# Attention and feed-forward in one kernel: row maxima and the turning of their first half moved to later steps, a projection moved to an earlier one, the last rows normalised after the next rows' moments

## Chip, cores and metric

The kernel runs on one core of one Trainium2 chip. The metric is the device time of one execution in microseconds (us); the profile adds one traced execution, in which "span" is the time from the core's first to its last instruction.

## What is computed

The input is 16 sequences of 512 rows of 256 numbers. Each goes through attention of 16 heads of 16 dimensions with a linear position bias, a residual and a layer norm, then a gated feed-forward (256 to 1024 to 256), a residual and a layer norm:

```python
q, k, v = split_heads(x @ Wq + bq), split_heads(x @ Wk + bk), split_heads(x @ Wv + bv)
scores = jnp.einsum('bhqd,bhkd->bhqk', q, k) * scale + slopes * (key_position - query_position)
x = layernorm(x + (softmax(scores) @ v, heads joined) @ Wo + bo)
probs = softmax(x @ Wr.T)
y = (gelu(x @ W1[7] + b1[7]) @ W2[7] + b2[7]) * probs[:, 7:8]
out = layernorm(x + y)
```

## The kernel before

Everything is in float32 accuracy: each operand is split into a high and a low part, and a projection is three matmuls for each 128 rows of its contraction.

**Slots and steps.** Attention runs in 17 slots, s = -1 to 15, each a written-out list of 64 steps (`STEPS`). In slot s TensorE (PE) forms the scores of sequence s for the exponential, one head and 128 keys a step (L622, into two banks `ps_exp` in turn). ScalarE (ACT) takes the exponential (L880), and every fourth step PE multiplies four results with the values (L632, `ps_pv`). Heads 0 to 7 are used in steps 0 to 31, heads 8 to 15 in steps 32 to 63; the two halves are called f = 0 and f = 1.

**Row maxima.** Before its exponentials, a sequence's scores are formed once the other way round (L651, `ps_max`) and VectorE (DVE) takes their maxima (L1035). There are 32 such pairs, one in every even step. `MAX_FROM` = 14 says that pair 0 of sequence s + 1 is in step 14 of slot s; pairs 0 to 24 are then in slot s, and pairs 25 to 31 in steps 0 to 12 of slot s + 1. Slot -1 has only the pairs of sequence 0 (25 of them), slot 15 only the last seven. PE may run two pairs ahead of DVE.

**Turning the maxima ("nm").** When all 16 pairs of a half are reduced, PE turns them by four small matmuls (L715), ACT copies the high part (L943), DVE forms the low part (L1066, `m_parts`), and SyncE (SP) issues four small DMAs (`maxima`, L445) that write them as extra rows of `qs`. The first exponential's matmul of a half waits for these DMAs (`m_landed`): half 0 at step 0 of the next slot, half 1 at step 32. The list `USES` places the other uses of one shared bank `ps_side`: the values ("v"), the output projection ("wo"), the turnings ("nm") and the four projections of sequence s + 2 ("proj" 0 to 3: q and k of half 0, q and k of half 1). A projection is filled in two parts, four steps apart; at its step ACT (L930) and DVE (L1042) read it.

**SP's queue.** SP issues nearly all DMAs in one fixed order. `save` writes a projection's two parts to DRAM (2 DMAs of 256 KB, L433). `load` brings them back into the layout of the score matmuls: six DMAs of 128 KB, each into 16 partitions, for q, and six for k (L390). `move` gathers the context (5 small DMAs, L459 and L461) once ACT has kept it (`keep_context`, L885, steps 3, 19, 35, 51). The second half of a slot's order is: `save` k of half 0; `load` q of half 0; `maxima` of half 0; `move` 2; `load` k of half 0; `save` q of half 1.

**Feed-forward.** Sixteen more slots (`f_slot`) follow, one for each sequence. For each of four blocks of 128 rows DVE runs `epilogue` (L1169 to L1182: bias, gate and residual, statistics, moments), GpSimd (POOL) forms the inverse deviation (L1352, L1354), and DVE normalises (L1190; in the last slot `f_normalise_last`, L1198, block by block, each stored by its own DMA, L595). Slot 15 of the attention also splits the feed-forward's weights on DVE (`split_weight`, L1079 to L1088, behind steps 13, 16, 37 and 41).

Of the kernel before, what the change touches and what calls it, by code (L numbers as in the profile page):

```python
# [12 lines left out]
BATCH, SEQ, DIM = 16, 512, 256  # L13
# [25 lines left out]


STEPS = 64
MAX_FROM = 14

USES = ((7, "v", 0), (15, "v", 1), (19, "wo", 0), (23, "nm", 1), (31, "proj", 0),
        (35, "wo", 1), (43, "proj", 1), (47, "nm", 0), (55, "proj", 2), (63, "proj", 3),
        (3, "wr", 0), (7, "yt", 0), (11, "yt", 1))

IN_PARTS = ("proj", "v")
# [23 lines left out]
FIRST, LAST = -1, BATCH - 1  # L72
# [11 lines left out]
EPILOGUE_BEHIND = (3, 5, 7)  # L84


def within(s, lo, hi):

    return lo <= s <= hi
# [49 lines left out]
def layers(nc, io, y1, out, q_parts_dram, k_parts_dram, rows_dram, inv_dram):  # L139
    with ExitStack() as ctx:  # L140
# [224 lines left out]
        def has_a(s):  # L365
            return within(s, -1, BATCH - 3)
# [28 lines left out]
        def _(sync):  # L395
# [39 lines left out]
            def load(a, e, f, columns=range(PAIRS // CH), signal=None, which=(0, 1)):  # L435
                for k in which:
                    load_stack(sync, k, a, e, f, columns, signal)

            def maxima(s, e, f):

                sync.wait_ge(side_read, used(s, "nm", f))
                for odd in range(2):
                    for part in range(2):
                        row = HALF * odd + ROW_MAX + part
                        sync.dma_start(qs[e][row:row + 1, 4 * f:4 * f + 4, :].bitcast(F32),  # L445
                                       m_parts[f][4 * odd:4 * odd + 4, part:part + 1, :].bitcast(F32)).then_inc(m_landed[f], 16)
# [47 lines left out]
            def slot(s, e):  # L494
                more = within(s, 0, BATCH - 2)
                if has_a(s - 1):
                    save(s + 1, 1, 1)
                if has_w(s):
                    move(s - 1, GROUPS - 1)
                if more:  # L500

                    wait(sync, exp_full, s * STEPS)
                    load(s + 1, 1 - e, 1, which=(0,))
                if has_o(s - 1):
                    keep(s - 3)
                if has_w(s):
                    store_reciprocals(s - 1)
                if has_e(s):
                    move(s, 0)
                    maxima(s, e, 1)  # L510
                if more:
                    load(s + 1, 1 - e, 1, which=(1,))
                if has_a(s):
                    sync.wait_ge(xt_low, s * 2 + 6)
                    if s + 3 < BATCH:
                        sync.dma_start(xt[:], xt_view[s + 3]).then_inc(x_in, 16)
                if has_w(s):
                    widen(s - 1)
                if has_a(s):
                    save(s + 2, 0, 0)  # L520
                if has_e(s):
                    move(s, 1)
                if s == BATCH - 2:
                    load_feed_forward()
                if has_w(s):
                    if has_o(s):
                        sync.wait_ge(side_read, used(s, "wo", 1))
                    sync.dma_start(x_res[:], x_view[s - 1]).then_inc(xres_in, 16)
                if has_a(s):
                    save(s + 2, 0, 1)  # L530

                    wait(sync, exp_full, s * STEPS + STEPS // 2)
                    if s != FIRST:
                        load(s + 2, e, 0, which=(0,))
                if within(s, -1, BATCH - 2):
                    maxima(s, 1 - e, 0)
                if has_e(s):
                    move(s, 2)
                if has_a(s):
                    load(s + 2, e, 0, which=(0, 1) if s == FIRST else (1,))  # L540
                    save(s + 2, 1, 0)
                if s == BATCH - 2:
                    load_first_rows()

# [465 lines left out]
        def _(dve):  # L1010
# [201 lines left out]
            def f_slot(s, e, has_n, has_f):  # L1212
# [20 lines left out]
                for i in range(HC):  # L1233
                    if has_n:
                        dve.wait_ge(f1_act, count(n * HC + i + 1))
                        nc.vector.tensor_copy(h_hi[1 - e][:, i, :], act_out[:, i % 4, :]).then_inc(h_high, 1)  # L1236
                        if i % 2:
                            dve.wait_ge(h_high, count(n * HC + i + 1))
                            nc.vector.tensor_tensor(h_lo[1 - e][:, i, :], act_out[:, i % 4, :], h_hi[1 - e][:, i, :].bitcast(F32),  # L1239
                                                    ALU.subtract).then_inc(h_low[1], 1)  # L1240
                    for kind, j, at in reads_behind(s, i):
                        read(kind, j, at, 0)
                    if begin and i == 3:
                        invert(BATCH - 1)
                    if begin and i == 6:
                        statistics(0, BATCH)
                        statistics(1, BATCH)
                    if begin and i == 7:
                        means(0, BATCH - 2)
                        means(1, BATCH - 2)  # L1250
                    if first and i == 1:
                        normalise(0, BATCH - 2)
                    if first and i == 3:
                        normalise(1, BATCH - 2)
                    if first and i == 5:
                        statistics(0, BATCH + 1)
                        statistics(1, BATCH + 1)
                    if first and i == 6:
                        means(0, BATCH - 1)
                        means(1, BATCH - 1)  # L1260
                    if has_n and i == HC - 1:
                        dve.wait_ge(r_full, count(n + 1))
                        nc.vector.tensor_reduce(logits[:].rearrange("p t (x a) -> p t x a", a=1), ps_r.rearrange("p t k x -> p t x k"), AX_X,
                                                ALU.add).then_inc(r_step, 1)
                        dve.wait_ge(r_step, count(n * 6 + 1))
                        nc.vector.tensor_reduce(column(top[:]), logits[:], AX_X, ALU.max).then_inc(r_step, 1)
                        dve.wait_ge(r_step, count(n * 6 + 2))
                        nc.vector.tensor_tensor(shifted[:], logits[:], column(top[:]).to_broadcast([P, TILES, EXPERTS]),
                                                ALU.subtract).then_inc(r_step, 1)
                    if has_f and i in EPILOGUE_BEHIND:  # L1270
                        if not has_n:
                            f_normalise_last(EPILOGUE_BEHIND.index(i))
                        epilogue(s, e, EPILOGUE_BEHIND.index(i) + 1)
                if first:
                    normalise(0, BATCH - 1)
                    normalise(1, BATCH - 1)
# [138 lines left out]
```

## Time and profile before

| | |
|---|---|
| median of 3 runs | 1327.34 us (1327.32 to 1327.86) |
| the profiled execution | 1328.92 us, span 1327.1 us |
| busy: PE | 1280.0 us (96%) |
| busy: DVE | 1035.7 us (78%) |
| busy: ACT | 840.2 us (63%) |
| busy: POOL | 248.5 us (19%) |
| mean granted TensorE clock | 0.982 of full speed |
| mean DMA rate | 120 GB/s |

The attention takes the first two thirds of the span, the feed-forward the rest. Busy shares are means over stages with different limits. A row of the timeline gives start, duration, engine, line, operation, tiles, shapes and count, and in square brackets how long the engine was idle before it and what ended that.

### The profile page before, as it was taken

Reading aid. Unit: us, or ns where it says so; the run is one execution under the profiler, and the core shown is the slowest. Engines: PE = TensorE matmul, PEld = TensorE weight load, DVE = VectorE, ACT = ScalarE, POOL = GpSimd, SP = SyncE. Lnnn points to the kernel's source line nnn. Section 1 sums busy time; section 2 is a strip of 40 time slices with the busy share of each in tenths; the row PEclk is TensorE's granted clock in tenths of the full one; section 3 lists DMA queues with packets and bytes.
Section 4 is the critical chain, followed back from the end, with each engine's and each line's share of the span. In section 5 each row is a group of like instructions: output and inputs, shape, how many; then the busy total and the mean of one; then the engine's idle time right before and its main releaser. Section 6 shows DMA issues by size and latency. Waiting matters only on the chain.

```text
span 1327.1 us, 23184 instructions
## 1 busy us (share of the span) xinstructions
PE 1280.0 (96%) x8071; PEld 754.3 (57%) x8071; DVE 1035.7 (78%) x1537; ACT 840.2 (63%) x1491; POOL 248.5 (19%) x207
## 2 busy tenths in 40 slices
PE   4899999999999999999999999898999999999997
PEld 3434343444444444444434444346899999999996
DVE  5878888888889888888898888854956656656655
ACT  2178888787787887877878878776333333333331
POOL 0000102112021021120210211213422222222222
PEclk8699999999999999999999999999999999999999
DMA  7856758758677677686766865723121211211220
GB/s 205 137 120 129 155 107 186 157 114 191 127 163 148 128 185 153 121 192 128 161 150 122 182 147 116 197 63 86 47 84 48 91 51 47 78 64 47 64 79 32
DMA packets 119108, 159.30 MB, mean 120 GB/s; under 512 B 20536, under 2 KB 64968, under 8 KB 118984
## 3 DMA queue, kind: packets, MB, share of 16 engines
q1 hardware_dynamic: 117968, 156.64, 51.8%
q10 hardware_dynamic: 1056, 1.57, 0.7%
q8 instruction: 48, 0.79, 0.3%
q14 instruction: 36, 0.29, 0.1%
HBM read 97.34 MB, written 50.99 MB: 112 GB/s over the span
## 4 chain that ended last, share of the span: by engine, by line
PE 89%; DVE 6%; ACT 2%; DMA 1%; issue 1%; POOL 0%; ACTq 0%; SPq 0%; POOLq 0%; DVEq 0%
PE ps_exp L622 19%; PE ps_pv L632 18%; PE ps_max L812 13%; PE ps_max L835 13%; PE ps_max L651 7%; PE ps_side L680 4%; PE ps_side L608 4%; DVE mx L1035 3%; PE ps_side L609 2%; PE ps_side L610 2%; PE ps_side L682 2%; PE ps_side L681 2%; PE ps_side L715 1%; PE ps_pv L793 1%; PE ps_exp L778 1%
## 5 line engine op out<-in xcount | busy, mean ns | idle before, releaser
L1035 DVE TENSOR_REDUCE mx<-ps_max 128x2 f32<-128x1024 f32 x512 | 615.7, 1218 | 73.2 <-PE ps_max L651 71.7
L880 ACT ACTIVATE probs<-ps_exp 128x512 f32<-128x512 f32 x1024 | 556.1, 596 | 163.4 <-PE ps_exp L622 160.6
L622 PE MATMUL ps_exp<-qs,ks 52*128 52x512 f32 x1024 | 384.3, 453 | 5.9 <-ACT probs L880 5.9
L651 PE MATMUL ps_max<-ks,qs 50*128 50x512 f32 x1024 | 373.2, 460 | 13.5 <-DMA ks<-k_parts_dram 7.7
L622 PEld LDWEIGHTS ps_exp<-qs,ks 52*128 52x128 f32 x1024 | 158.7, 185 | 296.6 <-ACT probs L880 256.5
L632 PE MATMUL ps_pv<-probs,vals 128*32 128x512 f32 x2048 | 273.6, 606 | 1.1 <-ACT probs L880 1.1
L1000 ACT ACTIVATE act_out<-ps_max,b 128x512 f32<-128x512 f32 x128 | 88.1, 691 | 175.5 <-PE ps_max L812 173.3
L835 PE MATMUL ps_max<-w,h_hi 128*128 128x256 f32 x1024 | 191.8, 287 | 0.3 <-DVE h_lo L1239 0.2
L812 PE MATMUL ps_max<-xt_hi,w 128*128 128x512 f32 x512 | 182.4, 401 | 2.6 <-DVE xt_lo L1219 2.6
L835 PEld LDWEIGHTS ps_max<-w,h_hi 128*128 128x128 f32 x1024 | 161.1, 190 | 4.5 <-DVE ffn L1169 0.5
L651 PEld LDWEIGHTS ps_max<-ks,qs 50*128 50x128 f32 x1024 | 149.0, 190 | 25.4 <-DVE mx L1035 15.2
L835 PE MATMUL ps_max<-w,h_lo 128*128 128x256 f32 x512 | 144.8, 283 | 0.0
L1236 DVE CAST h_hi<-act_out 128x512 fp32r<-128x512 f32 x128 | 56.5, 444 | 101.8 <-ACT act_out L1000 101.8
L1306 POOL TENSOR_TENSOR ctx_rows<-ctx_rows,inv_wide 128x1024 f32<-128x1024 f32 x16 | 37.9, 2370 | 474.1 <-DMA inv_wide<-inv_dram 474.1
L1338 POOL TENSOR_TENSOR h_lo<-act_out,h_hi 128x512 fp32r<-128x512 f32 x64 | 83.1, 1298 | 223.8 <-DVE h_hi L1236 223.8
L812 PEld LDWEIGHTS ps_max<-xt_hi,w 128*128 128x128 f32 x512 | 96.7, 189 | 22.4 <-issue 3.4
L812 PE MATMUL ps_max<-xt_lo,w 128*128 128x512 f32 x256 | 100.6, 393 | 0.0
L835 PEld LDWEIGHTS ps_max<-w,h_lo 128*128 128x128 f32 x512 | 97.2, 190 | 0.0
L632 PEld LDWEIGHTS ps_pv<-probs,vals 128*32 128x32 f32 x2048 | 40.3, 108 | 90.9 <-issue 77.0
L1310 POOL TENSOR_TENSOR ct_lo<-ctx_rows,ct_hi 128x512 fp32r<-128x512 f32 x32 | 41.5, 1297 | 173.9 <-ACT ct_hi L892 173.9
L680 PE MATMUL ps_side<-xt_hi,w_hi 128*128 128x512 f32 x112 | 56.3, 502 | 0.0
L1000 ACT ACT_TABLE_LOAD x16 | 20.5, 1283 | 52.7 <-PE ps_max L812 52.7
(142 smaller groups left out, 1475.8 us busy)
## 6 DMA issues: line engine op xcount, KB each, us to landing
qs<-q_parts_dram SPq DMA_DIRECT2D x186, 128.0 KB, 4.5
ks<-k_parts_dram SPq DMA_DIRECT2D x180, 128.0 KB, 4.3
q_parts_dram<-q_parts SPq DMA_DIRECT2D x64, 256.0 KB, 5.4
k_parts_dram<-k_parts SPq DMA_DIRECT2D x64, 256.0 KB, 3.4
rows_to_turn<-attn_out SPq DMA_DIRECT2D x18, 512.0 KB, 4.7
xt<-in_inputs_turned SPq DMA_DIRECT2D x16, 512.0 KB, 6.3
ctx_rows<-ctx_t SPq DMA_DIRECT2D x256, 32.0 KB
inv_wide<-inv_dram SPq DMA_DIRECT2D x32, 256.0 KB
```

The lines of the kernel that those rows point to most:

```text
L608: nc.tensor.matmul(out, l_hi, r_hi, start=i == 0, stop=False)
L622: nc.tensor.matmul(ps_exp[u % 2][:], ks[e][low:low + ROWS_EXP, c, kt * P:(kt + 1) * P], qs[e][low:low + ROWS_EXP, c, :], start=True, stop= ...
L632: last = nc.tensor.matmul(ps_pv[32 * j:32 * j + 32, :], vals[e][:, kt, 4 * g + j, :], probs[:, 4 * (tick % 2) + j, :], start=kt == 0, stop ...
L651: last = nc.tensor.matmul(ps_max[n % 2][:, odd, :], qs[e][low:low + ROWS_MAX, c, qt * P:(qt + 1) * P], ks[e][low:low + ROWS_MAX, c, :], st ...
L680: nc.tensor.matmul(ps_side[:], w_hi[:, k, part, at], xt_hi[:, part], start=part == 0, stop=False)
L812: last = nc.tensor.matmul(bank, l[:, c, i * P:(i + 1) * P], r[:, c, :], start=c == 0 and k == 0, stop=c == CH - 1 and k == 2)
L835: last = nc.tensor.matmul(ps_2[t % 2][:, t // 2, :], l[e][:, c, ts], r[:, c, :], start=c == 0 and l is h_hi and r is w2_hi, stop=c == HC - ...
L880: nc.scalar.activation(probs[:, u % 8, :], ps_exp[u % 2][:], ACT.Exp).then_inc(exp_done, 1)
L1000: nc.scalar.activation(act_out[:, i % 4, :], bank, ACT.Gelu, bias=b1[:, i:i + 1]).then_inc(f1_act, 1)
L1035: nc.vector.tensor_reduce(mx[:, c // 4, qt, :].rearrange("p (o c) -> p o c", o=2)[:, :, c % 4:c % 4 + 1], ps_max[n % 2][:], AX_X, ALU.max) ...
L1236: nc.vector.tensor_copy(h_hi[1 - e][:, i, :], act_out[:, i % 4, :]).then_inc(h_high, 1)
L1338: nc.gpsimd.tensor_tensor(h_lo[1 - e][:, i, :], act_out[:, i % 4, :], h_hi[1 - e][:, i, :].bitcast(F32), ALU.subtract).then_inc(h_low[0], 1)
```

## The change

`MAX_FROM` becomes 20: every pair of row maxima is six steps later. Slot s now holds pairs 0 to 21 of sequence s + 1, and pairs 22 to 31 are in steps 0 to 18 of slot s + 1. The turning of half 0 moves from step 47 to step 55, "proj" 2 from step 55 to step 51. In SP's order the two loads of half 0 are issued together, and `maxima` of half 0 comes behind `move` 2 and the `save` of q of half 1; in slot -1 it stays ahead of the loads. In the last `f_slot` each block's `f_normalise_last` comes behind the next block's `epilogue`.

```diff
-MAX_FROM = 14
+MAX_FROM = 20
 
 USES = ((7, "v", 0), (15, "v", 1), (19, "wo", 0), (23, "nm", 1), (31, "proj", 0),
-        (35, "wo", 1), (43, "proj", 1), (47, "nm", 0), (55, "proj", 2), (63, "proj", 3),
+        (35, "wo", 1), (43, "proj", 1), (51, "proj", 2), (55, "nm", 0), (63, "proj", 3),
         (3, "wr", 0), (7, "yt", 0), (11, "yt", 1))
...
                     wait(sync, exp_full, s * STEPS + STEPS // 2)
-                    if s != FIRST:
-                        load(s + 2, e, 0, which=(0,))
-                if within(s, -1, BATCH - 2):
-                    maxima(s, 1 - e, 0)
+                    if s == FIRST:
+                        maxima(s, 1 - e, 0)
+                    load(s + 2, e, 0)
                 if has_e(s):
                     move(s, 2)
                 if has_a(s):
-                    load(s + 2, e, 0, which=(0, 1) if s == FIRST else (1,))
                     save(s + 2, 1, 0)
+                if within(s, 0, BATCH - 2):
+                    maxima(s, 1 - e, 0)
                 if s == BATCH - 2:
                     load_first_rows()
...
                     if has_f and i in EPILOGUE_BEHIND:
+                        epilogue(s, e, EPILOGUE_BEHIND.index(i) + 1)
                         if not has_n:
+
                             f_normalise_last(EPILOGUE_BEHIND.index(i))
-                        epilogue(s, e, EPILOGUE_BEHIND.index(i) + 1)
```

## Rows read from the trace of the kernel before

**Rows 1.** The page: part 4, the chain by engine; part 5, the row maxima

```profile
PE 89%; DVE 6%; ACT 2%; DMA 1%; issue 1%; POOL 0%; ACTq 0%; SPq 0%; POOLq 0%; DVEq 0%
...
L1035 DVE TENSOR_REDUCE mx<-ps_max 128x2 f32<-128x1024 f32 x512 | 615.7, 1218 | 73.2 <-PE ps_max L651 71.7
```

**Rows 2.** Waits, whole span: total us, times, longest us

```profile
PE ps_side L715 <- DVE mx L1035: 6.6, 15, 0.5
...
PEld ps_exp L622 <- DMA qs<-m_parts: 1.3, 2, 0.9
```

**Rows 3.** Timeline of SP's queue, second half of slot 7

```profile
472.48 2.75 SPq L390 DMA_DIRECT2D qs<-q_parts_dram  x6
475.27 2.51 SPq L445 DMA_DIRECT2D qs<-m_parts  x4
477.88 3.35 SPq L459 DMA_DIRECT2D ctx_rows<-ctx_t  x4
...
481.90 2.79 SPq L390 DMA_DIRECT2D ks<-k_parts_dram  x6
484.79 0.84 SPq L433 DMA_DIRECT2D q_parts_dram<-q_parts  x2
```

**Rows 4.** Timeline of PE: step 47 of slot 7, and step 0 of slot 8

```profile
473.31 0.60 PE L715 MATMUL ps_side<-ident,mx 128*8 128x128 f32 x4 [0.45 <-DVE mx L1035]
...
486.78 0.50 PE L622 MATMUL ps_exp<-qs,ks 52*128 52x512 f32 x1
```

**Rows 5.** Line L390 in slot 7, its six q loads: time from issue to landing

```profile
DMA to landing us min/median/max: 3.3/4.2/4.9
```

**Rows 6.** The same for slot 7's six k loads

```profile
L390 SPq DMA_DIRECT2D ks<-k_parts_dram x6: 425/427/442, 481.9 to 484.3; - x6
...
DMA to landing us min/median/max: 3.1/4.3/5.2
```

**Rows 7.** The same for the two saves behind them (issued 484.8 and 485.2)

```profile
DMA to landing us min/median/max: 5.1/5.2/5.4
```

**Rows 8.** Slot 5: its six q loads, and step 0 of slot 6

```profile
L390 SPq DMA_DIRECT2D qs<-q_parts_dram x6: 319/426/427, 367.0 to 369.2; - x6
...
DMA to landing us min/median/max: 3.9/5.2/6.7
```

**Rows 9.** Timeline of PE, step 0 of slot 6

```profile
380.38 0.49 PE L651 MATMUL ps_max<-ks,qs 50*128 50x512 f32 x1
```

**Rows 10.** Line L390 in slot -1: twelve loads in a row

```profile
L390 SPq DMA_DIRECT2D qs<-q_parts_dram x6: 425/426/438, 54.3 to 56.7; - x6
L390 SPq DMA_DIRECT2D ks<-k_parts_dram x6: 412/426/1127, 57.1 to 59.5; - x6
...
DMA to landing us min/median/max: 3.0/5.9/8.1
```

**Rows 11.** Timeline of ACT, slot 7, steps 51 and 55

```profile
477.01 0.61 ACT L885 ACTIVATE ctx_t<-ps_pv 128x512 f32<-128x512 f32 x1
...
480.41 0.69 ACT L930 ACTIVATE q_parts<-ps_side,b_qk 128x512 fp32r<-128x512 f32 x1
```

**Rows 12.** Timeline of POOL in slot -1

```profile
33.19 2.50 POOL L1315 TENSOR_TENSOR xt_lo<-xt,xt_hi 128x512 fp32r<-128x512 f32 x2 [9.26 <-ACT xt_hi L900]
```

**Rows 13.** Timeline of PE in slot -1: the second sequence's first projection

```profile
36.60 0.79 PE L666 MATMUL ps_side<-xt_hi,w_hi 128*128 128x512 f32 x1
```

**Rows 14.** Timeline of DVE in slot 15, behind step 16

```profile
871.01 2.29 DVE L1082 TENSOR_TENSOR w<-w_raw,w 128x2048 fp32r<-128x2048 f32 x1
```

**Rows 15.** Timeline of DVE, the last 15 us

```profile
1315.12 0.41 DVE L1198 TENSOR_SCALAR f_out<-f_out,f_moments,f_rstd 128x256 f32<-128x256 f32 x1 [1.12 <-POOL f_rstd L1354]
...
1321.76 0.42 DVE L1169 TENSOR_TENSOR ffn<-ps_max,b 128x256 f32<-128x256 f32 x1
...
1324.57 0.41 DVE L1198 TENSOR_SCALAR f_out<-f_out,f_moments,f_rstd 128x256 f32<-128x256 f32 x1 [1.08 <-POOL f_rstd L1354]
```

**Rows 16.** Timeline of PE: its last matmul

```profile
1318.77 0.28 PE L835 MATMUL ps_max<-w,h_lo 128*128 128x256 f32 x1
```

## The prediction, made before the changed kernel was run

> **What bounds the kernel now.** I read first which engine the chain of waits runs through: PE, with 89% of the span [rows 1]. The work of each sequence's maxima and exponentials is unchanged, so in the attention only two things can move the time: a place where PE stands idle, and the ends of the pipeline, where fewer engines run side by side.
>
> Second, the table of waits, for the idle places. PE waits for the reduced maxima ahead of the turning of half 0 in 15 slots, 0.45 us each and 6.6 in all; for the landed rows `m_parts` it waits only twice, 1.3 us in all [rows 2]. The first is what the move of the turning from step 47 to 55 can remove: pair 15 is now in step 50, five steps ahead instead of three. The second is what it puts at risk: from step 55 to step 0 of the next slot are nine steps instead of 17.
>
> Third, SP's queue in one undisturbed slot beside PE's own times, because `maxima` also moves behind other DMAs. In slot 7 PE begins the turning at 473.31 and the first exponential of slot 8 at 486.78 [rows 4]: 13.5 us for 17 steps, so 0.8 us a step and some 7.1 us for nine. SP has issued the turned rows by 477.8 [rows 3], 9 us ahead of their use.
>
> **The change, step by step: steady slots.** The turning now starts at about 486.8 - 7.1 = 479.7. The way from the turning's start to the issue of its DMAs took 475.27 - 473.31 = 2.0 us [rows 3, 4], so by 482 the data is there. SP isn't ready much later: its twelve loads follow each other from 472.5 and take 2.75 + 2.79 us, to 478.0; `move` 2 starts there as before (477.9) and is done by 481.9, the save takes 0.84, and the four `maxima` DMAs 2.51 [rows 3]. They are issued from 482.8 to 485.3. SP's own time alone would leave 1.5 us for the landing.
>
> What decides is what lies ahead of them in the DMA queue. Today only the six q loads do; now twelve loads, the move and 512 KB of saves. I take it that the queue is worked off in order, because in slot 7 the two saves, issued at 484.8 and 485.2, take 5.1 to 5.4 us [rows 7] and so land just behind the last k load, which was issued at 484.3 and lands 5.2 later, at 489.5 [rows 6]. The terms for slot 7:
> - the last q load lands at 474.8 + 4.9 = 479.7 [rows 3, 5] (it is issued 0.43 before the six end)
> - six k loads directly behind: now they land from 485.0 (481.9 + 3.1) to 489.5, five gaps of 0.9 us [rows 6], so six take 5.4: 485.1. Slot -1 has twelve loads in one run, and there the last lands at 59.5 + 8.1 = 67.6, 13.3 us after the first issue at 54.3 [rows 10]; from 472.5 that gives 485.8
> - the saves end 485.2 + 5.4 - 489.5 = 1.1 us behind the last load [rows 6, 7]: 486.2
> - the turned rows behind them: 0.5 us, my estimate. No row has their landing. From below it is nothing, from above the 0.9 us of a whole load, as they hold a sixteenth of its bytes. 486.7
>
> PE asks for them at 486.8: slot 7 just makes it. Slot 5 doesn't. There the first q load is issued at 367.0, the last at 369.2, landing 6.7 us later, at 375.9 [rows 8], and PE needs the rows at 380.4 [rows 9]. 375.9 + 5.4 + 1.1 + 0.5 = 382.9, so PE stands for 2.5 us. The fourteen slots with loads (0 to 13) lie between these two; their mean wait is taken as (0 + 2.5) / 2 = 1.25, and 14 of them make **+17.5 us**. These waits are counted against today's boundaries of the slots, and PE asks no later for having lost its 0.45 us at step 47, so that gain is swallowed where PE waits. It stays only in the one slot without loads and in those that just make it; 3 x 0.45 = 1.3 us at most.
>
> Bounds of this term: from below, k loads at the q loads' pace in slot 7, (479.7 - 475.8) / 5 = 0.8, saves 1.0, turned rows nothing: 5.8 us behind the last q load, so slot 7 waits for nothing, slot 5 for 1.3, in all some 9 us. From above, the five small DMAs of `move` 2 as long as a load (0.9) and the turned rows 0.9: 1.3 us more in each slot, in all 36.
>
> Here a rule of the Trainium skill speaks for a longer wait. Its page "SBUF — State Buffer", section "Door 1: The DMA port swizzle", holds 16 partitions to four ports and about 109 GB/s, so the 128 KB of a load would take 1.2 us; the rows have 0.9 [rows 6], about 145 GB/s, and the trace doesn't agree with it. By the rule each wait would be 6 x 0.3 = 1.8 us longer and the steady term 17.5 + 14 x 1.8 = 43.
>
> **ACT at step 51.** Projection 2 now meets `keep_context`, 0.61 and 0.69 us on ACT in one step [rows 11], where each had its own. ACT is then up to 0.6 us late with the next exponential, and PE, with two banks, up to as much. Some of it is covered by PE's own fill in that step. From nothing to 0.6 a slot; I take 0.2. Where PE waits at the boundary for DMAs this costs nothing more, since the wait takes it in.
>
> **Slot -1.** It loses three pairs, 3 x 1.2 us of DVE [rows 1]. But its first projection for sequence 1 now comes behind pair 5 instead of pair 8 and needs `xt_lo`, which POOL finishes at 33.19 + 2.50 = 35.7 [rows 12]; today that projection starts at 36.6 [rows 13]. So only 0.9 us of the 3.6 can come out. The turning, eight steps later, then lands some 1 to 2 us after slot 0 could begin. Net +0.5, from -0.9 to +2.
>
> **Slot 15.** It gains these three pairs (steps 14, 16, 18), and DVE has to reduce them between the splits of the weights, the longest 2.29 us [rows 14]. PE pays some 0.3 us a pair, and turning 1 at step 23 waits for pair 31: DVE's 3 x 1.2 us less the room it had there, about 1.0 us. +1.9, from 0 to +3.
>
> **The last slot.** Today the chain goes round DVE and POOL for each block: moments, 1.12 us idle for POOL, normalise, next epilogue, three times over [rows 15]. With the epilogue first, POOL's 1.12 us lies behind it. The last epilogue (1321.76) then waits only for the last matmul, which ends at 1318.77 + 0.28 = 1319.05 [rows 16], modelled, and would itself start a little earlier as its bank is read sooner. The end moves by 1321.8 - 1318.7 = **-3.1 us**. Its own normalise still waits 1.08 for POOL; block 2's lies in that wait.
>
> **Sum** on the profiled execution's time, 1328.92 (span 1327.1 and 1.8 around it), which is 1.6 above the median: 17.5 + 0.5 + 1.9 - 3.1 = +16.8. The same on the median of 1327.34: 1344.1, predicted 1344.
>
> **The rivals.**
> 1. *The DMAs land in time.* One mechanism: from slot 7's own pace downwards, if the queue takes the k loads in under about 4 us, or the turned rows don't queue behind them, no slot waits. Then each of 15 slots keeps its 0.45 less 0.2 for ACT, -3.8: with the ends -3.8 + 0.5 + 1.9 - 3.1 = -4.5, 1323 (1319 to 1325). For it: idle DMA time between the two loads today, 479.7 to 485.0, is put to use [rows 3, 5, 6]. Against it: the twelve loads in a row of slot -1 took 13.3 us [rows 10]. It decides at six k loads under 4 us. The Trainium skill's page "DMA: Bandwidth & Descriptors", section "Specifications", would have it so: it gives the fabric 435 GB/s, and by that the twelve loads are through in 3.6 us.
> 2. *ACT becomes late instead.* No wait for DMAs, but the full 0.6 us at step 51: 15 x (0.6 - 0.45) = +2.3, less 0.7 from the ends: 1329. For it: 0.61 + 0.69 in one step [rows 11]; against it: PE fills a projection in the same step.
> 3. *The backlog is worse.* Upper bound of the steady term, 36 - 0.7: 1363. For it: slot 5's backlog [rows 8]; against: slot 7's pace.
>
> **How the numbers follow.** Waits of a mean 0.6 to 2.1 us a slot (1334 to 1357): 0.72, the forecast. Rival 1: 0.16. Rival 2, and small waits that cancel the gains (1325 to 1334): 0.09. Rival 3 above 1357: 0.03. A measurement can tell about 0.2%, 2.7 us, from no change: faster (below 1324.7) 0.16, within 0.04, slower 0.80. The likeliest case's own range is 1334 to 1357; the range given, 1326 to 1357, also takes in the small waits and leaves out rival 1 and the far end.
>
> **What would show it.** In the profile after: PE's first exponential of nearly every slot idle by 0 to 3 us, put down to the DMA `qs<-m_parts`, longest after the slots whose q loads land late; twelve loads of L390 in one row of SP's queue, landing over some 13 us; no wait of the turning of half 0 for `mx`; the slots about 54.4 us apart instead of (486.8 - 380.4) / 2 = 53.2 [rows 4, 9]; the last epilogue within 0.2 us of PE's last matmul and the tail 3 us shorter. I am wrong if the first exponential of a slot follows the last matmul before it without a gap; then the queue ahead of the turned rows was shorter than I take it.

## The result and the profile after

The changed kernel takes 1389.98 us (median of 4 runs, 1378.81 to 1399.19) against 1327.33 us of the kernel before on the same chip: a ratio of 1.0467, 95% interval 1.0435 to 1.0499. It is slower, as forecast, but by 62.7 us instead of the forecast 17, and outside the range. Its profiled execution took 1390.03 us.

The page after, parts 1, 4 and 5: busy time by engine, the chain by engine, and the exponentials' matmul (answers to [rows 1]):

```profile
PE 1305.7 (94%) x8071; PEld 765.9 (55%) x8071; DVE 1036.4 (75%) x1537; ACT 838.3 (60%) x1491; POOL 249.2 (18%) x207
...
PE 71%; SPq 10%; DMA 10%; DVE 5%; issue 2%; ACT 2%; POOL 0%; ACTq 0%; POOLq 0%; DVEq 0%
...
L622 PE MATMUL ps_exp<-qs,ks 52*128 52x512 f32 x1024 | 397.8, 465 | 48.6 <-DMA qs<-m_parts 42.5
```

The chain now runs for 20% of the span through SP and its DMAs, where it was 1% before. PE's busy time has grown by 26 us (1280.0 before) although the work is the same; I had not reckoned with that.

The waits after (total us, times, longest; answers to [rows 2]). The wait of the turning (L715) for `mx` is gone from the table; the wait for the landed rows has taken its place in every slot:

```profile
PE ps_exp L622 <- DMA qs<-m_parts: 42.5, 15, 4.9
...
PE ps_exp L622 <- ACT probs L880: 6.0, 14, 0.5
```

The stretch from the first exponential of slot 0 to that of slot 14, before and then after (columns: the stretch, its length in us, busy us and instructions of PE, PEld, DVE, ACT and POOL, granted TensorE clock, DMA share, GB/s):

```profile
60.34:805.78 745.44, 736.74 (x4651) 317.63 (x4649) 658.26 (x739) 598.65 (x1115) 108.59 (x75) 0.99 0.71 148
```

```profile
60.48:868.38 807.90, 763.90 (x4649) 329.38 (x4649) 660.31 (x740) 597.51 (x1116) 109.00 (x75) 0.96 0.69 138
```

These fourteen slots are 62.5 us longer: the whole loss is here. PE's idle time goes from 745.44 - 736.74 = 8.7 to 807.90 - 763.90 = 44.0 us, +35.3, of which the fourteen waits for the rows are 42.0 (3.00 each; the fifteenth of the table, 0.46 us, is ahead of slot 0) and the lost waits of L715 -6.6. PE's busy time goes up by 27.2 us for the same matmuls, while DVE, ACT and POOL stay as they were. That second part is PE's clock, 0.96 of full in place of 0.99.

SP's queue between slots 2 and 3 of the kernel after (answers to [rows 3]), and PE there (answers to [rows 4]):

```profile
218.89 2.67 SPq L390 DMA_DIRECT2D qs<-q_parts_dram  x6
224.46 2.65 SPq L390 DMA_DIRECT2D ks<-k_parts_dram  x6
227.20 2.42 SPq L459 DMA_DIRECT2D ctx_rows<-ctx_t  x4
229.66 0.60 SPq L461 DMA_DIRECT2D sums<-ctx_t  x1
230.37 0.91 SPq L433 DMA_DIRECT2D q_parts_dram<-q_parts  x2
231.31 2.58 SPq L445 DMA_DIRECT2D qs<-m_parts  x4
```

```profile
229.57 1.06 PE L632 MATMUL ps_pv<-probs,vals 128*32 128x512 f32 x8
...
236.52 0.49 PE L622 MATMUL ps_exp<-qs,ks 52*128 52x512 f32 x1 [4.31 <-DMA qs<-m_parts]
...
237.29 1.93 PE L632 MATMUL ps_pv<-probs,vals 128*32 128x512 f32 x8
```

The q loads end at 221.6, but the k loads start only at 224.46. The chain of waits says why: they read what the save of k has written, and that save, its second part issued at 217.72, lands at 224.46. The piece of the chain for this boundary, beginning and end (start, us, what):

```profile
217.72 6.72 DMA k_parts_dram<-k_parts
224.46 0.30 SPq L390
...
233.32 3.16 DMA qs<-m_parts
```

Here SP stands 2.9 us with the turned rows behind it in its queue. Such a wait comes 9 times; this is the longest, all together are 8.1 us, 0.9 on average. It is not in the table of before, where `maxima` and `move` 2 filled the gap between the two loads. SP's waits, after:

```profile
SPq L390 <- DMA k_parts_dram<-k_parts: 8.1, 9, 2.9
```

Second, look at the first and the last row of PE above: eight L632 matmuls take 1.93 us behind the wait, where eight take 1.06 before it. The windows around the wait give the granted clock (same columns as above):

```profile
233.00:236.50 3.50, 0.00 (x0) 0.00 (x0) 0.72 (x1) 0.00 (x0) 0.00 (x0) 1.00 0.67 247
236.50:240.00 3.50, 3.48 (x16) 1.01 (x16) 1.87 (x3) 1.10 (x3) 0.00 (x0) 0.57 0.04 10
240.00:242.00 2.00, 2.00 (x16) 1.20 (x18) 1.23 (x1) 1.73 (x4) 0.00 (x0) 0.90 0.00 0
242.00:244.00 2.00, 2.00 (x15) 0.79 (x16) 1.54 (x2) 1.48 (x4) 0.00 (x0) 1.00 0.15 33
```

PE stood still; then it works without a gap at nearly the lower of its two levels, 1.2 GHz, for some 3.5 us, and is back at 2.4 GHz by 242. The Trainium skill's page "TensorE: Matmul & The Clock Gate", section "Part 1: The HAM clock gate (the "warmup" mystery)", says that "the default state is throttled, and activity releases the throttle". The trace agrees in that the clock comes back while PE works; the 3.5 us in which PE stood still were themselves read at 1.00. Behind the wait of 4.2 us ahead of slot 12 the clock was low for longer:

```profile
749.80:753.50 3.70, 3.70 (x16) 1.20 (x16) 1.87 (x3) 1.09 (x2) 0.00 (x0) 0.50 0.01 2
753.50:757.50 4.00, 4.00 (x18) 2.06 (x18) 1.92 (x2) 2.64 (x5) 0.00 (x0) 0.50 0.07 16
```

But not every wait has that price. Three slots of the kernel after, each from its first exponential to the next slot's:

```profile
412.19:469.93 57.74, 55.48 (x337) 24.21 (x337) 47.76 (x55) 42.92 (x80) 8.57 (x6) 0.95 0.66 135
469.93:524.35 54.42, 52.85 (x336) 23.10 (x336) 47.66 (x55) 42.80 (x80) 8.57 (x6) 1.00 0.69 144
749.80:811.76 61.96, 57.02 (x337) 24.57 (x338) 47.75 (x55) 42.81 (x80) 8.56 (x6) 0.91 0.68 130
```

The same matmuls take PE 52.9 us in the middle slot, 55.5 and 57.0 in the others. The waits ahead of the three slots were 3.92, 2.25 and 4.19 us.

The last slot, DVE and then PE's last matmul (answers to [rows 15] and [rows 16]):

```profile
1382.87 0.42 DVE L1169 TENSOR_TENSOR ffn<-ps_max,b 128x256 f32<-128x256 f32 x1 [0.84 <-PE ps_max L835]
...
1385.68 0.41 DVE L1198 TENSOR_SCALAR f_out<-f_out,f_moments,f_rstd 128x256 f32<-128x256 f32 x1 [0.79 <-POOL f_rstd L1355]
```

```profile
1382.55 0.28 PE L835 MATMUL ps_max<-w,h_lo 128*128 128x256 f32 x1
```

The last epilogue now waits for PE's last matmul, as forecast. From the end of that matmul to the end of the span it is 5.4 us, before 8.1.

### The profile page after: what moved, and what is told of

The parts are those of the page before. It is cut to its first block, busy times and chain, and to the rows that moved or that the text cites. A ratio compares the mean times of both kernels' runs of the same rounds, so it can differ in the third digit from the quotient of the medians.

```text
span 1388.2 us, 23184 instructions
## 1 busy us (share of the span) xinstructions
PE 1305.7 (94%) x8071; PEld 765.9 (55%) x8071; DVE 1036.4 (75%) x1537; ACT 838.3 (60%) x1491; POOL 249.2 (18%) x207
## 4 chain that ended last, share of the span: by engine, by line
PE 71%; SPq 10%; DMA 10%; DVE 5%; issue 2%; ACT 2%; POOL 0%; ACTq 0%; POOLq 0%; DVEq 0%
PE ps_pv L632 13%; PE ps_exp L622 13%; PE ps_max L812 13%; PE ps_max L835 12%; PE ps_max L651 5%; DMA qs<-m_parts 4%; DMA k_parts_dram<-k_parts 4%; SPq L390 4%; PE ps_side L608 3%; SPq L459 2%; SPq L445 2%; PE ps_side L609 2%; PE ps_side L610 2%; PE ps_side L680 2%; DVE mx L1035 1%
## 5 line engine op out<-in xcount | busy, mean ns | idle before, releaser
L622 PE MATMUL ps_exp<-qs,ks 52*128 52x512 f32 x1024 | 397.8, 465 | 48.6 <-DMA qs<-m_parts 42.5
L651 PE MATMUL ps_max<-ks,qs 50*128 50x512 f32 x1024 | 381.9, 469 | 11.2 <-DMA ks<-k_parts_dram 7.8
L622 PEld LDWEIGHTS ps_exp<-qs,ks 52*128 52x128 f32 x1024 | 163.7, 190 | 353.4 <-ACT probs L880 256.0
L632 PE MATMUL ps_pv<-probs,vals 128*32 128x512 f32 x2048 | 283.7, 627 | 1.1 <-ACT probs L880 1.1
L651 PEld LDWEIGHTS ps_max<-ks,qs 50*128 50x128 f32 x1024 | 152.8, 195 | 20.9 <-issue 10.5
L812 PEld LDWEIGHTS ps_max<-xt_hi,w 128*128 128x128 f32 x512 | 96.7, 189 | 22.3 <-issue 3.4
L632 PEld LDWEIGHTS ps_pv<-probs,vals 128*32 128x32 f32 x2048 | 40.9, 109 | 91.5 <-issue 80.2
L1000 ACT ACT_TABLE_LOAD x16 | 20.5, 1283 | 52.7 <-PE ps_max L812 52.7
```

What stands on the lines that cost most here:

```text
L622: nc.tensor.matmul(ps_exp[u % 2][:], ks[e][low:low + ROWS_EXP, c, kt * P:(kt + 1) * P], qs[e][low:low + ROWS_EXP, c, :], start=True, stop= ...
L632: last = nc.tensor.matmul(ps_pv[32 * j:32 * j + 32, :], vals[e][:, kt, 4 * g + j, :], probs[:, 4 * (tick % 2) + j, :], start=kt == 0, stop ...
L651: last = nc.tensor.matmul(ps_max[n % 2][:, odd, :], qs[e][low:low + ROWS_MAX, c, qt * P:(qt + 1) * P], ks[e][low:low + ROWS_MAX, c, :], st ...
L812: last = nc.tensor.matmul(bank, l[:, c, i * P:(i + 1) * P], r[:, c, :], start=c == 0 and k == 0, stop=c == CH - 1 and k == 2)
L1000: nc.scalar.activation(act_out[:, i % 4, :], bank, ACT.Gelu, bias=b1[:, i:i + 1]).then_inc(f1_act, 1)
```

## The experiments

Two questions: what makes the rows late, and why the time grows by more than the waits. Each diff is against the kernel after unless it says otherwise; where a kernel has more or fewer lines above a statement, its line number is shifted by 2 to 6. "Before" is the kernel before on the same chip, at 1326.6 to 1327.3 us.

### 1. SP's order alone undone

```diff
                     wait(sync, exp_full, s * STEPS + STEPS // 2)
-                    if s == FIRST:
-                        maxima(s, 1 - e, 0)
-                    load(s + 2, e, 0)
+                    if s != FIRST:
+                        load(s + 2, e, 0, which=(0,))
+                if within(s, -1, BATCH - 2):
+                    maxima(s, 1 - e, 0)
                 if has_e(s):
                     move(s, 2)
                 if has_a(s):
+                    load(s + 2, e, 0, which=(0, 1) if s == FIRST else (1,))
                     save(s + 2, 1, 0)
-                if within(s, 0, BATCH - 2):
-                    maxima(s, 1 - e, 0)
```

> The changed kernel with SP's order of before: q loads of half 0, maxima, move 2, k loads, save of q of half 1. The steps stay as changed (turning in step 55, projection 2 in step 51, row maxima from step 20). Queue theory (the turned rows land late because twelve loads, a move and two saves are ahead of them): they are issued as soon as DVE is done, some 4.8 us ahead of step 0, and land behind the q loads alone; PE waits 0 to 0.5 us in a slot, the slots are 52.8 to 53.3 us apart, the time about 1322 us. Rival, steps theory (nine steps are too few for turning, issue and landing whatever the order): PE still waits 2 to 3 us in a slot, 1360 us or more. Rival, ACT theory (projection beside keep_context): no wait for m_parts, but slots over 53.4 us and a time of 1328 or more.

Measured 1321.36 us (1318.12 to 1322.28), ratio to before 0.9948 (0.9931 to 0.9964). The slots are 52.8 us apart, none of 1 to 14 waits for its rows, and what is left of that wait is a single one ahead of slot 0:

```profile
PE ps_exp L622 <- DMA qs<-m_parts: 2.3, 1, 2.3
```

So all 68.6 us between this kernel and the changed one come from where SP issues six k loads and four small DMAs. The new steps of maxima, turning and projection do not show as a cost; ACT, at step 51 with 0.61 + 0.69 us of work, makes nothing late that can be seen.

### 2. The save behind the turned rows

```diff
                 if has_e(s):
                     move(s, 2)
-                if has_a(s):
-                    save(s + 2, 1, 0)
                 if within(s, 0, BATCH - 2):
                     maxima(s, 1 - e, 0)
+                if has_a(s):
+                    save(s + 2, 1, 0)
```

> The changed kernel with only the save of q of half 1 put behind maxima instead of ahead of it; twelve loads and move 2 stay ahead. Queue theory: the rows land earlier by what the saves took behind the last load (1.9 us in the mean of 14 slots), so PE's mean wait falls from 3.0 to about 1.1 us; 26 us less from that and part of the clock loss with it: 1345 to 1364 us. Steps theory: no change, 1385 to 1395.

Measured 1369.01 us (1364.37 to 1380.54), above the expected 1345 to 1364; ratio 1.0303 (1.0281 to 1.0326). The mean wait ahead of slots 1 to 14 is 2.10 us against 3.00 (of the 13 waits below one, 0.89 us, is ahead of slot 0):

```profile
PE ps_exp L622 <- DMA qs<-m_parts: 30.2, 13, 4.1
```

The save was worth 0.9 us a slot and the wait is not 1.1 as expected: the rows still land 1.9 us behind the last load, with only `move` 2 between them. That is what led to experiment 9.

### 3. Only the last slot's order (against the kernel before)

```diff
                     if has_f and i in EPILOGUE_BEHIND:
+                        epilogue(s, e, EPILOGUE_BEHIND.index(i) + 1)
                         if not has_n:
                             f_normalise_last(EPILOGUE_BEHIND.index(i))
-                        epilogue(s, e, EPILOGUE_BEHIND.index(i) + 1)
```

> The kernel before with only the last slot's edit: each block's normalise behind the next block's epilogue. Tail theory (POOL's time for the deviation lies behind the next epilogue, and the last epilogue waits for PE's last matmul alone): the stretch from PE's last matmul to the end falls from 8.1 to 5.4 us; with PE's own 0.3 us less 1324.3 us in all. Rival (the later store of a block delays the end): no gain, 1327.

Measured 1324.92 us (12 runs, 1322.15 to 1326.82), ratio 0.9979 (0.9970 to 0.9988). The tail is worth 2.3 us alone, and the end of PE's last matmul is 5.4 us ahead of the span's end, as in the kernel after.

### 4. PE kept at work while it waits

Twelve matmuls at step 0 of slots 1 to 14, ahead of the wait for the rows; the exponential's own matmul overwrites what they write, so nothing of the computation changes.

```diff
+                if u == 0 and 0 < b < BATCH - 1:
+                    wait(pe, exp_done, b * STEPS + u - 1)
+                    for _ in range(FILLED):
+                        nc.tensor.matmul(ps_exp[0][:], w_hi[:, 0, 0, 0:P], w_hi[:, 0:2, 0], start=True, stop=True)
```

> The changed kernel with 12 matmuls of 512 columns more at step 0 of slots 1 to 14, ahead of PE's wait for the landed rows. Their result is overwritten by the next matmul, so they only keep PE at work for about 2.6 us of its mean wait of 3.0. Clock theory (after the wait the granted clock is 0.57 for some 3.5 us, which makes PE 25 us slower over the slots): the slots' mean clock goes from 0.95 to about 1.00, and the time falls by 15 to 25 us less some 5 us for slots whose wait was shorter than the matmuls, to 1368 to 1380. Rival (the slower stretch has another cause than PE's idle time): the clock stays, and the time is 1390 or more.

Measured 1367.36 us (1365.40 to 1371.58), ratio 1.0305 (1.0281 to 1.0329). The kernel does more on PE and is 22.6 us faster than without it. The same 680 us of both kernels, after and then this one:

```profile
180.00:860.00 680.00, 646.35 (x3983) 281.71 (x3980) 562.49 (x646) 506.16 (x946) 100.42 (x69) 0.96 0.68 138
```

```profile
180.00:860.00 680.00, 675.01 (x4236) 307.25 (x4232) 578.20 (x666) 520.46 (x973) 104.14 (x73) 1.00 0.69 142
```

The rows land only 0.5 us sooner (on average 16.0 us after the first q load's issue in place of 16.5), and the filler and the waits that are left together cost more than the waits did: the fourteen slots are 48.4 us longer than in experiment 8, where the waits alone made 42.0. What has gone is nearly all of the time at the lower clock, 0.96 becoming 1.00 (over all fourteen slots 0.99, as in the kernel before). Of the waits that are left, listed below, the 2.7 us ahead of slot 2 are still followed by 3.4 us at 0.50, the shorter ones by none:

```profile
PE ps_exp L628 <- DMA qs<-m_parts: 9.9, 7, 2.7
```

### 5. The turning two steps later, in step 49 (against the kernel before, with the last slot's order)

```diff
-        (35, "wo", 1), (43, "proj", 1), (47, "nm", 0), (55, "proj", 2), (63, "proj", 3),
+        (35, "wo", 1), (43, "proj", 1), (49, "nm", 0), (55, "proj", 2), (63, "proj", 3),
```

> The kernel before with the last slot's edit and the turning of half 0 in step 49 instead of 47; row maxima, projection 2 and SP's order stay. If PE's 0.45 us wait for DVE ahead of the turning is all that can be gained in a slot: it is gone in 15 slots, the slots are 52.7 us apart, 1327.1 - 6.6 - 2.9 = 1317.6 us. Rival (the later turning pushes maxima, move 2 and the k loads back until something else waits): 1322 or more.

Measured 1339.62 us (1338.04 to 1341.24), ratio 1.0095 (1.0082 to 1.0108), where I expected a gain. This miss shows what the change's own choice of steps avoids. PE, steps 48 to 51 of slot 7:

```profile
480.86 0.49 PE L622 MATMUL ps_exp<-qs,ks 52*128 52x512 f32 x1 [0.45 <-ACT probs L880]
...
482.77 0.60 PE L715 MATMUL ps_side<-ident,mx 128*8 128x128 f32 x4
...
484.76 0.50 PE L680 MATMUL ps_side<-xt_hi,w_hi 128*128 128x512 f32 x1 [0.73 <-DVE m_parts L1066]
```

The wait for `mx` is gone, but projection 2's first part has to be filled at step 51 into the bank `ps_side` that the turning's reader on DVE still holds: 10.2 us over 14 slots. And PE now stands 0.45 us for ACT at step 48. In the kernel before, step 47 held the wait for `mx` and the turning's own matmuls, and both gave ACT time; which of the two had covered for it is not shown. In experiment 1, where the first part of projection 2 is filled at step 47, the wait for `mx` is gone as well and none for ACT comes. Here the wait for ACT doubles, from 14 times to 29:

```profile
PE ps_exp L622 <- ACT probs L880: 12.7, 29, 0.5
PE ps_side L680 <- DVE m_parts L1066: 10.2, 14, 0.7
```

### 6. Only the k loads ahead of the turned rows (against the kernel before)

```diff
-                    if s != FIRST:
-                        load(s + 2, e, 0, which=(0,))
-                if within(s, -1, BATCH - 2):
+                    if s == FIRST:
+                        maxima(s, 1 - e, 0)
+                    load(s + 2, e, 0)
+                if within(s, 0, BATCH - 2):
                     maxima(s, 1 - e, 0)
...
-                    load(s + 2, e, 0, which=(0, 1) if s == FIRST else (1,))
```

> The kernel before with only the k loads of half 0 moved ahead of maxima, right behind the q loads; turning stays in step 47, everything else too. Queue theory: the rows land behind twelve loads, about 8.2 + 5.7 + 0.6 = 14.5 us after the first q load where PE needs them after 13.9: waits of 0 to 1.5 us, mean 0.6, in 14 slots, and in some of them a low clock after it; 1330 to 1345 us. Steps theory (only the later step matters): no wait, 1327 us.

Measured 1352.14 us (1342.86 to 1356.25), ratio 1.0178 (1.0130 to 1.0227): above what I expected, with a mean wait of 1.13 us instead of 0.6.

```profile
PE ps_exp L622 <- DMA qs<-m_parts: 15.8, 10, 3.4
```

This is notable because the turning is at step 47 here and SP has the data early: six more loads in front of four small DMAs are enough. The rows land 0.7 us behind the last load (14.84 and 14.11 us after the first q load's issue). The waits add up to 15.8 us and the time grows by 25.

### 7. Wait without any DMA change (against the kernel before)

PE stands at step 0 of slots 1 to 14 until DVE has read projection 3. Nothing of the DMAs or the computation is changed.

```diff
+                if u == 0 and 0 < b < BATCH - 1:
+                    pe.wait_ge(side_read, used(b - 1, "proj", 3))
```

> The kernel before with one wait more: at step 0 of slots 1 to 14 PE waits until DVE has read projection 3 of step 63, which is some 1.6 us after PE would go on. No DMA is late and nothing else is changed. If a wait costs its own length alone: 14 x 1.6 = 22 us more, 1349 us, the granted clock 1.00. Clock theory (idle time of PE itself brings the clock down behind it): 1355 to 1385 us, with the granted clock at 0.5 for some us behind part of the waits.

Measured 1361.30 us (1356.99 to 1362.93), ratio 1.0255 (1.0234 to 1.0275). The wait is nearly the same in all 14 slots, at most 1.6 us, and adds up to 21.9:

```profile
PE ps_exp L625 <- DVE k_parts L1045: 21.9, 14, 1.6
```

The median grows by 34. In the traced execution the fourteen slots are 31.4 us longer than those of the kernel before: 21.9 us of them are these waits, and PE's busy time has grown by 9.0 us (736.74 before) for the same matmuls:

```profile
60.15:837.03 776.88, 745.72 (x4650) 319.45 (x4647) 662.68 (x740) 599.68 (x1116) 108.62 (x75) 0.98 0.67 142
```

Three slots with that same wait ahead of them, and then the beginning of the last:

```profile
390.30:445.00 54.70, 52.73 (x336) 22.96 (x336) 47.76 (x55) 43.07 (x80) 8.52 (x6) 1.00 0.65 142
445.00:502.70 57.70, 55.65 (x336) 23.98 (x336) 47.90 (x55) 42.97 (x80) 8.56 (x6) 0.94 0.66 142
557.60:616.70 59.10, 57.12 (x336) 24.83 (x336) 47.95 (x55) 43.08 (x80) 8.55 (x6) 0.91 0.64 136
```

```profile
557.60:561.30 3.70, 3.70 (x21) 1.83 (x22) 2.87 (x4) 2.51 (x5) 0.00 (x0) 0.75 0.49 179
561.30:565.00 3.70, 3.70 (x17) 1.16 (x18) 1.45 (x2) 1.24 (x3) 0.00 (x0) 0.50 0.16 35
```

In the first slot the clock stays at full speed and the slot is as long as before plus the wait. In the last it falls after the wait to half, and the slot is 4.4 us longer. No DMA was moved, so together with experiment 4 this shows the clock's loss to be a price of PE's standing still; and the same wait has it in some slots and not in others.

### 8. The k loads back behind the turned rows

```diff
-                    load(s + 2, e, 0)
+                    load(s + 2, e, 0, which=(0, 1) if s == FIRST else (0,))
                 if has_e(s):
                     move(s, 2)
-                if has_a(s):
-                    save(s + 2, 1, 0)
                 if within(s, 0, BATCH - 2):
                     maxima(s, 1 - e, 0)
+                if has_a(s):
+                    if s != FIRST:
+                        load(s + 2, e, 0, which=(1,))
+                    save(s + 2, 1, 0)
```

> The changed kernel with SP's order: q loads, move 2, maxima, k loads, save. Against the first experiment only move 2 is ahead of maxima. Queue theory: five small DMAs cost the queue little and SP issues them before the turned rows are there, so PE waits no more than there and the time is the same, 1319 to 1323 us. If a good part of the late landing came from move 2: waits of some 1 us, 1330 us or more.

Measured 1321.09 us (1320.23 to 1323.82), ratio 0.9961 (0.9948 to 0.9974). SP's queue in slot 7 of this kernel:

```profile
469.99 2.66 SPq L390 DMA_DIRECT2D qs<-q_parts_dram  x6
474.26 2.43 SPq L459 DMA_DIRECT2D ctx_rows<-ctx_t  x4
476.73 0.60 SPq L461 DMA_DIRECT2D sums<-ctx_t  x1
478.47 2.49 SPq L445 DMA_DIRECT2D qs<-m_parts  x4
481.01 2.78 SPq L390 DMA_DIRECT2D ks<-k_parts_dram  x6
```

`move` 2 stays ahead of the turned rows, the k loads and the save come behind, and none of slots 1 to 14 waits; the one wait left is ahead of slot 0:

```profile
PE ps_exp L624 <- DMA qs<-m_parts: 0.9, 1, 0.9
```

`move` 2 has next to no price here: on average the rows land 2.0 us after the last of them is issued, in experiment 1, where `move` 2 comes behind them, 1.9. The Trainium skill's page "DMA: Bandwidth & Descriptors", section "Queues, rings and completion order", says that each DMA engine takes its descriptors in ring order and that a semaphore's increment lands only after every earlier write of that engine; the trace agrees, since the four small DMAs take longer when big ones are ahead of them (from the last issue to the landing 4.0 us on average in the kernel after, 3.16 in the slot above) than when those follow (2.0 here).

### 9. The turned rows ahead of `move` 2 and the save, behind all twelve loads

```diff
                     load(s + 2, e, 0)
+                if within(s, 0, BATCH - 2):
+                    maxima(s, 1 - e, 0)
                 if has_e(s):
                     move(s, 2)
                 if has_a(s):
                     save(s + 2, 1, 0)
-                if within(s, 0, BATCH - 2):
-                    maxima(s, 1 - e, 0)
```

> The changed kernel with maxima right behind the twelve loads; move 2 and the save of q of half 1 come after it. In the second experiment, where only the save was behind, the rows still landed 1.9 us behind the last load. If move 2's five small DMAs take over a microsecond of that (move theory), the rows now land 0.7 us behind the last load, 14.8 us after the first, PE's mean wait is 1.2 to 1.5 us in 14 slots, and the time 1342 to 1358. Rival (the turned rows' own DMAs are slow behind a backlog, move 2 costs nothing): the mean wait stays at 2 us or more, 1362 or more.

Measured 1344.63 us (1332.66 to 1347.33), ratio 1.0104 (1.0064 to 1.0144), with a mean wait of 0.88 us. The time is inside what I expected, the wait below the expected 1.2 to 1.5. Of the ten waits one, 2.0 us, is ahead of slot 0:

```profile
PE ps_exp L622 <- DMA qs<-m_parts: 14.3, 10, 2.0
```

From experiment 2 to this one only `move` 2 leaves the front: 2.10 - 0.88 = 1.2 us of wait a slot for five small DMAs.

### 10. Experiment 8 with the maxima back at step 14

```diff
-MAX_FROM = 20
+MAX_FROM = 14
```

> The kernel of the eighth experiment (turning in step 55, projection 2 in step 51, q loads, move 2, maxima, k loads, save; the last slot's edit) with the row maxima back where they were, from step 14. If the later row maxima give nothing and cost something at the pipeline's end (slot 15): some 1 us less than there, 1318 to 1321 us. If the shift itself is what takes PE's wait away in the slots, the slots are again 53.2 us apart and the time is 1325 or more.

Measured 1320.09 us (1319.29 to 1320.94), ratio 0.9950 (0.9936 to 0.9963), the lowest time of all and 6.5 us under the kernel before on its chip. The six steps of the maxima by themselves do nothing in the steady slots. Beyond the tail's 2.3 us, what helps is the turning at 55 with projection 2 at 51: 1324.92 - 1320.09 = 4.8 us in the medians. In the traces the fourteen slots take 738.6 us here and 744.5 in experiment 3: 5.9 less, nearly 14 x 0.45.

### What the order's parts are worth together

| kernel | ahead of the turned rows, from the first q load on | mean wait, us | time, us |
|---|---|---|---|
| after | q, k loads, `move` 2, save | 3.00 | 1390.0 |
| experiment 2 | q, k loads, `move` 2 | 2.10 | 1369.0 |
| experiment 9 | q, k loads | 0.88 | 1344.6 |
| experiment 8 | q loads, `move` 2 | 0 | 1321.1 |

The waits are those of the one traced execution, in experiments 2 and 9 the slowest of four (1380.5 and 1347.3); the times are medians. So the save costs 0.9 us of wait and `move` 2 1.2; the landings, 16.5, 15.7 and 14.5 us after the first q load's issue, agree. With the k loads alone in front 0.9 is left; it is so little only because the rows had time to spare.

And the time grows by more than the waits. Taken from the same traces, the fourteen slots are 69.2 us longer for 42.0 of waits in the kernel after, 59.6 for 29.3 in experiment 2 and 24.9 for 12.3 in experiment 9, each against experiment 8; in experiments 7 and 6, against the kernel before, 31.4 for 21.9 and 22.3 for 15.8. That is 1.4 to 2.0 us of time for each us of wait; where PE is kept at work (experiment 4) hardly any clock is lost.

## What the prediction had right, and the step that failed

**Direction and place: right.** All of the loss is in the fourteen slots with loads, at the first exponential's wait for `qs<-m_parts` and just behind it, and the cause of the wait is that the turned rows queue behind other DMAs. Rival 1 (the DMAs land in time) and rival 2 (ACT late) fell: with the order undone or the k loads put back the time is 1321, near rival 1's 1323, and no wait for ACT is added at step 51. The turning's wait for `mx` went, and the gain of it was swallowed by the wait at the boundary, as written. (The 1.3 us for `m_parts` that I read as a wait of PE in [rows 2] is one of PEld, the weight load; PE itself had none.)

**The steady slots' term: mis-sized, 17.5 against 62.5.** This is the step that failed, in two ways.

The first is the mean wait, 1.25 us against today's boundaries. What came out is 2.5: 35.3 us of idle time over 14 slots. Averaged over the fourteen slots from the landing of each DMA, in us after the first q load's issue:

| | prediction | kernel after |
|---|---|---|
| last q load lands | 8.05 | 8.40 |
| last k load behind it | +5.4 | +5.71 |
| last save behind that | +1.1 | +1.86 |
| turned rows behind that | +0.5 | +0.55 |
| PE needs them (kernel before) | 13.93 | 13.93 |
| late | 1.1 | 2.6 |

(The forecast's 1.25 is the mean of slots 5 and 7; against the mean need its terms give 1.1. Behind those two slots it had 2.5 and 0 us, and PE waited 3.9 and 1.6.) The turned rows were well estimated. The largest part, 0.76 of the 1.5 us, is the step "five small DMAs of `move` 2", which I costed at nothing in the forecast, without a reason, and at up to 0.9 in the upper bound; experiments 2 and 9 give 1.2. The rest is the k loads, held in SP by the landing of k's own save 9 times (0.9 us on average), and q loads a little later than in slots 5 and 7. Slot 7's pace (0.9 us a load) held. The other side of the comparison is that PE now asks at 13.56, 0.4 us earlier than before, so the wait as PE shows it is 3.0.

The second way is a term that the sum did not have. I priced each wait at its own length. But PE falls to the lower clock behind many of them, and PE's busy time rose by 27.2 us. Experiment 7 shows the loss with a wait that has nothing to do with DMAs (9 us for 14 waits of 1.6), and experiment 4 takes it out while the rows land only 0.5 us sooner (-22.6). With the right waits but without this term the forecast would have been 1327.3 + 35.3 - 0.7 = 1362, still outside the range, which ended at 1357; with it, 1389. The upper bound of the term, 36 us, held the waits' part (35.3) and not the clock.

**The bounds.** Rival 3, the worse backlog (1363), was given 0.03 and came closest: its 36 us of waits are what PE's idle time grew by, and the clock's 27 on top make 1390. It got too little because I took slot 7's saves, which had no `move` between them and the loads, as the price of the whole queue behind the k loads.

**The 0.9 us of a load.** I held it against the 1.2 us worked out from the Trainium skill's page "SBUF — State Buffer", and that comparison does not hold. The six loads of a stack write six different groups of 16 rows (`load_stack`), and each takes 3.1 to 5.2 us from issue to landing [rows 6]; so several are under way at once, and 0.9 us between two landings is not the time of one. These rows speak neither for the 1.2 us nor against it.

**The ends: right in sign.** Slot -1: the first exponential of slot 0 is at 60.48 instead of 60.34, +0.1 for a forecast +0.5; that it fits is partly luck, as experiment 9, with the same slot -1, has it at 62.6. Slot 15: from its first exponential to PE's last matmul 462.8 us instead of 461.7, +1.2 for +1.9. The tail: 8.1 to 5.4 us, -2.7 for -3.1, and alone (experiment 3) 2.3 in time. The three parts make -1.4 against the forecast -0.7.

**ACT at step 51: 0.2 a slot.** Nothing of it can be seen: PE's wait for ACT is 6.0 us in 14 places after and 6.1 in 15 with the order undone. Experiment 5 shows that ACT's lateness does count near this place when step 47 is left without other work of PE.

**Open.** Why a wait of one length costs clock in one slot and none in the next isn't told by the traces beyond that it does. The four executions of the changed kernel lie 20 us apart, from 1378.81 at a mean clock of 0.970 to 1399.19 at 0.951, so the count of such waits probably differs from one execution to the next. The wait ahead of slot 0, 0.5 us in the kernel after and 2.3 in experiment 1, was not looked into. In experiment 5 PE's busy time over the fourteen slots is also 4 us above experiment 3's at the same clock; why is not known.

## What to carry to other kernels

Price a new wait of TensorE not at its length alone; here each us of it came to 1.4 to 2.0 us. Read the granted clock in the windows just behind existing waits, and count what the same matmuls take there. A small DMA that something waits for belongs ahead of bulk transfers in its queue, and small DMAs ahead of it are not free either: list everything in front of it, and whether any of them is itself held by another's landing. And look for what an existing short wait, and the work beside it, cover before you move them; with PE's 0.45 us for `mx` and the turning out of step 47, as long a wait for ACT came up.

## What the runs showed of the hardware that I had not expected

- TensorE's granted clock fell to 0.50 to 0.57 of full (the 1.2 GHz level) for 3 to 10 us, late in waits of 1.6 to 4.9 us or just behind them, and the slot's matmuls then took 1.5 to 4.4 us longer (54.3 to 57.1 instead of 52.7 to 52.9 of busy time). After other waits, of 1.6 and 2.3 us, it stayed at 1.00.
- Twelve matmuls put in ahead of each wait made the kernel 22.6 us faster.
- Five small DMAs of `move` 2 ahead of four others let these land 1.1 us later behind a backlog of twelve loads (experiments 2 and 9), and by no more than 0.3 where only the q loads were ahead (experiments 8 and 1: 12.9 and 12.6 us after the first q load's issue).
